# A wait on TensorE's scores ahead of GpSimd's two scatters in a fused attention and mixture-of-experts kernel

### What is the reference?

```python
# cross-attention, 16 heads of width 16, 77 keys
q, k, v = split(layernorm(x) @ Wq), split(ctx @ Wk), split(ctx @ Wv)
S = where(key < valid_lens, q @ k.T / sqrt(16), -1e20)
x = x + merge(softmax(S) @ v) @ Wo
# routed and shared experts: 16 routed, 2 of them per token, and 2 shared
u = layernorm(x)
s = softmax(u @ centroids.T + expert_biases)
g = top_2_of(s)
routed = sum_e g[e] * (u @ Wr[e].T + br[e])
shared = (sum_e u @ Ws[e].T + sum_e bs[e]) / 2
out = x + u + routed + shared
```

### What does the change do?

GpSimd gets one more wait before a tile's scatters: in stretches 3 to 13 it waits until `s_psum` has reached s + 3, that is until `scores(s + 2)` are done. TensorE issues these in its own stretch s + 1, after the first transposes. In stretches 14 to 18 nothing is added. No instruction of another engine changes.

```diff
@@ -487,6 +487,8 @@
                     pool.wait_ge(id_ready, t + 1)
                     pool.wait_ge(u_ready, t + 1)
                     pool.wait_ge(row1_ready, t + 1)
+                    if is_tile(s + 2):
+                        pool.wait_ge(s_psum, s + 3)
                     pool.wait_ge(filled[t], 16)
                     for c in range(TOPK):
                         nc.gpsimd.indirect_dma_start(
```

### What did one profiled run look like?

How to read it: one execution, slowest core, us unless ns; L and a number is a source line. 1 busy time by engine, 2 the same in 40 slices (tenths; PEclk the granted TensorE clock), 3 DMA queues, 4 the chain that set the end, 5 groups by cost and what they waited for, 6 DMA issues and landing times.

```text
span 271.5 us, 5156 instructions
## 1 busy us (share of the span) xinstructions
PE 223.9 (82%) x1561; PEld 190.4 (70%) x1561; DVE 152.5 (56%) x481; ACT 94.1 (35%) x221; POOL 118.4 (44%) x208
## 2 busy tenths in 40 slices
PE   0597999999899999999977979788699499688692
PEld 0586788888688888778876758676478387566481
DVE  1658879677666688766684363655534033140451
ACT  3233454555455456455444210321223122120021
POOL 5310434272445543445544370167475566665000
PEclk9999999999999999999999576999599869999598
DMA  5999999999999999995100123576543644200996
GB/s 175 364 439 426 397 291 351 410 407 375 397 393 383 383 392 391 396 393 213 41 19 26 41 92 103 156 210 194 151 144 118 168 131 130 83 0 1 338 353 238
DMA packets 25322, 65.93 MB, mean 243 GB/s; under 512 B 4171, under 2 KB 20685, under 8 KB 22864
## 3 DMA queue, kind: packets, MB, share of 16 engines
q1 hardware_dynamic: 16768, 52.64, 53.6%
q0 software_dynamic: 3840, 8.42, 9.3%
q10 hardware_dynamic: 4688, 4.54, 5.0%
HBM read 21.26 MB, written 46.42 MB: 249 GB/s over the span
## 4 chain that ended last, share of the span: by engine, by line
PE 68%; issue 7%; DVE 7%; DMA 7%; ACT 5%; another core or an unknown queue 2%; ACTq 2%; POOL 1%; POOLq 0%; DVEq 0%
PE O L803 13%; PE B L762 7%; PE A L729 6%; PE B L876 5%; PE S L729 5%; PE S L813 5%; PE S L774 4%; PE B L943 4%; DMA wr<-y 4%; PE T L729 4%; PE T L943 4%; PE O L943 3%; PE A L943 3%; ACT xnT L364 2%
## 5 line engine op out<-in xcount | busy, mean ns | idle before, releaser
L498 POOL DMA_INDIRECT y<-yrow,lrow x48 | 47.5, 990 | 37.8 <-DVE yrow L707 22.2
L492 POOL DMA_INDIRECT lists<-urow,pos x32 | 32.9, 1028 | 16.3 <-issue 15.7
L349 ACT ACTIVATE pT<-T 128x512 f32<-128x512 f32 (+1 forms) x48 | 25.2, 525 | 35.3 <-PE T L729 33.7
L426 ACT ACTIVATE uTl<-S 128x256 f32<-128x256 f32 x48 | 17.2, 383 | 51.7 <-PE S L729 31.1
L597 DVE TENSOR_REDUCE rowmax<-S 128x16 f32<-128x1232 f32 x16 | 23.1, 1441 | 15.5 <-PE S L774 15.4
L803 PE MATMUL O<-vfront,pT 128*128 128x34 f32 x256 | 30.2, 273 | 1.4 <-DVE logits L655 1.4
L803 PEld LDWEIGHTS O<-vfront,pT 128*128 128x128 f32 x256 | 29.9, 192 | 1.6 <-DVE logits L655 1.6
L729 PE MATMUL T<-const,s_sb 128*128 128x128 f32 (+1 forms) x160 | 25.4, 272 | 0.8 <-ACT pT L349 0.8
L607 DVE TENSOR_TENSOR s_sb<-S,rowmax 128x512 f32<-128x512 f32 (+1 forms) x48 | 25.0, 575 | 0.0
L762 PE MATMUL B<-xnT,wq 128*128 128x128 f32 x128 | 19.2, 296 | 5.0 <-ACT xnT L364 5.0
L762 PEld LDWEIGHTS B<-xnT,wq 128*128 128x128 f32 x128 | 16.5, 202 | 6.9 <-issue 6.1
(11 more groups left out here) (168 smaller groups left out, 404.0 us busy)
## 6 DMA issues: line engine op xcount, KB each, us to landing
lists<-lrow SPq DMA_DIRECT2D x16, 2056.0 KB, 38.9
lrow<-lists SPq DMA_DIRECT2D x48, 128.5 KB
wr<-in_wrT SPq DMA_DIRECT2D x1, 4096.0 KB, 15.6
br<-in_br SPq DMA_DIRECT2D x1, 2048.0 KB, 20.5
wr<-y SPq DMA_DIRECT2D x8, 256.0 KB, 7.1
wr<-y ACTq DMA_DIRECT2D x8, 256.0 KB, 7.6
x<-in_x SPq DMA_DIRECT2D x2, 512.0 KB, 8.0
out<-x SPq DMA_DIRECT2D x8, 128.0 KB, 6.4
```

Source lines behind the costliest of these rows:

```text
L349: nc.scalar.activation(pT[t % 2][0:rows, c0:c1, :], T[0:rows, 0:c1 - c0, :], ACT.Exp).then_inc(p_ready, 1)
L492: nc.gpsimd.indirect_dma_start(out=lists, out_offset=bass.IndirectOffsetOnAxis(ap=pos[:, t, c:c + 1], axis=0), in_=urow[t % NR][c][:, :], ...
L498: nc.gpsimd.indirect_dma_start(out=y_dram, out_offset=bass.IndirectOffsetOnAxis(ap=lrow[:, k % NL, D:ROW].bitcast(i32), axis=0), in_=yrow[ ...
```

### How long did it take before?

| | |
|---|---|
| median of 3 runs | 273.76 us |
| lowest and highest | 271.21 and 274.52 us |
| the profiled execution's own time | 273.51 us |
| its span, first to last instruction | 271.5 us |
| mean granted TensorE clock | 0.933 |
| TensorE matmul busy | 223.9 us (82%) |
| VectorE busy | 152.5 us (56%) |
| GpSimd busy | 118.4 us (44%) |
| ScalarE busy | 94.1 us (35%) |
| first scatter starts, last one starts | 53.9 us, 162.4 us |

### What was expected?

The chain of waits through TensorE was taken as the bound, lengthened by ten late handoffs. From 273.51 us, 2.84 saved and nothing charged for the wait gave 270.67; plus 0.25 for the median, 270.9 us, range 269.2 to 272.6 (0.54).

### Did it help?

Run time went down by 1.3%.

The changed kernel takes 271.77 us (median of 20 runs, 267.08 to 282.26) against 273.88 us (20 runs, 269.93 to 278.69) of the kernel before on the same chip. The ratio is 0.987 with a 95% interval of 0.983 to 0.991; it leaves out the slow executions of both kernels, and by the medians of all twenty it is 0.992. So the change makes the kernel about 1% faster (1.3% by the ratio, 0.8% by the medians): clear of noise, and within 2%. Its profiled execution took 269.02 us, with a span of 267.2.

What follows compares the result with a forecast made beforehand.

Steps and rivals of the forecast that it cites:

- three signs: Forecast wrong if oT comes 1.4 us or later, exponentials follow their row without gap, or shared-experts part changes over 1.5 us.
- What bounds the kernel, and the late handoffs: First stage: the chain runs nearly all through TensorE; scatters beside scores delay ten handoffs, oT 1.41 to 2.21 against 1.26 us.
- In TensorE's scores, or in their signal: Something in one of these two is held until a scatter beside the scores is issued; the trace doesn't say what.
- So the first starts at 1.2 to 1.5: On GpSimd, the pair's first scatter starts 1.2 to 1.5 us after the scores' start; the pair ends at 3.6 to 4.0.
- The lag of a landing, 9.29 to 9.82 us: From end of a pair's issuing to the copy awaiting its landing: 9.29 us in an ordinary turn, 9.82 in the longest.
- I take nothing: Cost of late copies, shift chain and ScalarE's row behind the new wait: between nothing and 3 us, taken as nothing.
- my condition, from a lag of about 9.7 us on: The landing decides from this lag on; each us above it costs a us in each of some eight turns.
- The first rival: Scatters issue too late and their landing becomes the bound: 277.3 us with lags of 10.5; chance 0.09 for 274 or more.
- The sum of 2.84: Saving from ten late handoffs in the first stage: 2.65 us over nine turns plus 0.19 us for the tenth pair.
- the third rival: After the stage, half-clock spells shift the time 1.5 to 3 us either way: 268 or 273; chances 0.13 below, 0.08 above.
- a clock out of step: Outcome outside the forecast range because of half-clock spells: below 269.2 us, chance 0.13; above 272.6 us, chance 0.08.
- Second rival: The hold is not undone: another cause, or the scatter holds the next handoff instead; about 273.6 us, chance 0.16.

Runs made afterwards that it cites:

- late_more: The kernel before with a GpSimd memset of 1152 floats per partition ahead of each scatter pair in stretches 0 to 13, no new wait: 279.07 us.
- after_again: The changed kernel unedited, run again in the second group: 274.22 us (10 runs), ratio 0.999 (0.994 to 1.003 is not its interval; 0.994 to 1.004).
- beside_all: The kernel before with the scatter pair released by the transposes just ahead of the scores (t_psum) instead of by the scores: 275.36 us.

### Why was the prediction right?

The forecast was 270.9 us, 1.0% faster; measured 271.8 against 273.9, which is 0.8% by these medians and 1.3% by the ratio. The direction and the mechanism of the saving held. Part of the agreement is luck: two of the three signs that I had named for a wrong forecast came true. The exponentials follow their row without a gap in at least six turns, and the part from the shared experts on is 3.3 us shorter, more than 1.5.

- *What bounds the kernel, and the late handoffs.* Right. That the scatter beside the scores is the cause is shown from three sides: move it behind them and the handoff is free in ten of ten turns; push it 0.6 us later over them and the handoff gets 0.5 us later (late_more); put a memset in its place and nothing is held. "In TensorE's scores, or in their signal" is settled in part: the matmuls behind the scores start on time.
- *"So the first starts at 1.2 to 1.5."* Wrong, the mis-sized term. It starts at 1.75: from the signal to the first scatter 0.88 us pass, where I had 0.3 to 0.58, taken from rows in which GpSimd hadn't been waiting. The pair ends at 4.12 and not at 3.6 to 4.0.
- *The lag of a landing, 9.29 to 9.82 us.* 9.29 was no ordinary turn: the lags of before run from 8.7 to 9.8, and most are below 9.2. In the trace after they run from 8.5 to 10.6, five of nine above 9.7. The guess that a longer distance between pairs would shorten them was wrong.
- *"I take nothing" for what queues behind the wait.* Too low. It cost 0.61 us over nine turns in the profiled execution, at lags of 10.46 and 10.57 us. But my condition, from a lag of about 9.7 us on, was too strict, and with the pair's true end of 4.12 the same sum would even have said 9.4. Lags of 9.69 to 9.88 cost nothing in this trace and in after_again's, because exponentials up to 0.5 us late hold up nobody. The sum left this cover out, so two of its errors partly cancel. In other executions the wait seems to cost more: eight buffers, which take it away, take away the runs above 275 us too. The first rival is thus a true part of the kernel, but not at its price of 277.3: the median of after_again was 274.2, level with the kernel before.
- *The sum of 2.84.* The stage gave 2.04 from the fifth scores to the last, which is the 2.65 to 2.84 less the landing's 0.6. That the profiled span fell by 4.3 is mostly the clock: 3.0 us of it are one run of matmuls at full and not half speed, of the size that the third rival had. By its own time of 269.0 us the profiled execution lies just below the range of 269.2 to 272.6, where I had put a clock out of step.
- *Second rival.* The hold didn't move in the changed kernel, but beside_all shows how near that was: with the pair 0.8 us earlier, the next handoff in need was held by 0.27 us.
- *The rule against the change.* The Trainium skill's rule in "SBUF — State Buffer", section "Who interferes with whom", is that TensorE and ScalarE never wait on anyone. The traces agree with it as far as it goes: the maximum comes after 0.88 us beside a GpSimd that writes for 2.33 us, and beside a scatter TensorE's next matmuls start on time, 0.80 and 1.06 us after the scores. I had read more into it, that a scatter can't delay the scores' handoff, and that the measurements refute: it came after 1.32 to 2.11 us.

What stays open: by what path a scatter's issuing delays the news of TensorE's results, and why the delays are 0.5, 1.0 or 1.2 us by its position. Nor was a long execution of the changed kernel profiled, so that its landings come later there is inferred from the kernel with eight buffers.

### What carries over to other kernels?

If a handoff comes later in some turns than in others, look for what another engine was issuing in the turns where it is late, and not only at what the waiting engine is said to wait for; here GpSimd's indirect DMAs made TensorE's results known 0.5 us late, while TensorE itself ran on. A wait that moves such work away is worth it only if everything that queues behind the wait is still in time, and a buffer ring that the moved transfer frees must be deep enough to take the longest landing. With eight buffers, or with only the second scatter waiting, the gain held in all four comparisons (ratios of 0.986 to 0.992, one of them from four executions). Without either it held in one comparison of two.

### What did the runs show of the hardware that was not expected?

GpSimd starts an indirect DMA that waited for a TensorE signal 0.88 us after VectorE starts its own work on the same signal, but 0.24 us after it when another indirect DMA went before. An indirect scatter of 128 rows of about 1 KB lands 8.5 to 10.6 us after its issuing in the trace after, while padding keeps the transfer engines 0.87 busy. And a scatter whose issuing runs over the end of the scores delays their handoff by 0.5 to 1.2 us, by position, while a memset of 2.33 us at the same place doesn't. TensorE's own next matmuls start on time all the while, 0.80 and 1.06 us after the scores.
